# Expert numbers loaded by two, and attention's last steps in an order of their own

## The edit

The expert numbers are loaded for two steps at a time in place of 16; numbers that a later step of the engine still needs are kept, and only new ones are loaded. Steps 9 and later of an attention phase take the stages in the order of `LAST_STEPS`.

```diff
--- before.py
+++ after.py
@@ -24,7 +24,7 @@
 SLOTS = NT + E - 1
 REGION = N + P
 TAILS = 2 * E - 1
-LOADED_AT_ONCE = 16
+LOADED_AT_ONCE = 2
 SPARE = TAILS * P
 ROW = 2 * D + 4
 EPS_LN, EPS_LA = 1e-5, 1e-6
@@ -114,15 +114,19 @@
 
     def __init__(self, nc, w, engine, lags):
         self.nc, self.w, self.engine, self.lags = nc, w, engine, lags
+        self.of_slot, self.loaded = {}, 0
 
     def load(self, i, n):
-        lo, hi = max(i - max(self.lags), 0), min(i + n - min(self.lags), SLOTS)
+
+        lo, hi = self.loaded, min(i + n - min(self.lags), SLOTS)
         if lo >= hi:
             return
         _, values = self.nc.values_load_multi_w_load_instructions(
             self.w["expert"][0:1, lo:hi], engines=[self.engine], min_val=0, max_val=E - 1,
             skip_runtime_bounds_check_because="an expert is a sum of E - 1 values that are 0 or 1")
-        self.of_slot = dict(zip(range(lo, hi), values))
+        self.of_slot = {t: self.of_slot[t] for t in range(max(i - max(self.lags), 0), lo)}
+        self.of_slot.update(zip(range(lo, hi), values))
+        self.loaded = hi
 
     def of(self, t):
         return self.of_slot[t]
@@ -279,12 +283,21 @@
 
     AT_STEP_1 = {ACT_ORDER[0]: [("normalise", 0), ("turned", 0), ("queries", 0)], DVE_ORDER[0]: [("products", 0)],
                  PE_ORDER[0]: [("turn", 0), ("queries", 0), ("keys", 0), ("scores", 1)], POOL_ORDER[0]: []}
+    LAST_STEPS = {
+        ACT_ORDER[0]: [("outputs", 2), ("turned_scores", 1), ("scored", 1), ("logarithm", 3), ("scale", 3), ("centre", 3),
+                       ("ranks", 4), ("turned_z", 3)],
+        DVE_ORDER[0]: [("place", 5), ("where", 5), ("weigh2", 2), ("weigh3", 2), ("residual", 3), ("statistics", 3),
+                       ("aggregate", 3), ("best", 4), ("tied", 4), ("shifts", 3), ("ranked", 4), ("first", 4),
+                       ("counts", 5), ("chosen", 4)],
+        PE_ORDER[0]: [("combine", 3), ("total0", 2), ("total1", 2), ("total2", 2), ("total3", 2), ("turn_z", 4),
+                      ("scores", 1), ("scores_back", 1), ("rank", 4)], POOL_ORDER[0]: []}
 
     def sequence(order):
 
         steps = NJ + max(lag for _, lag in order) + BEHIND
         second = AT_STEP_1[order[0]] + [entry for entry in order if entry not in AT_STEP_1[order[0]]]
-        return [(name, i - lag) for i in range(steps) for name, lag in (second if i == 1 else order)
+        last = LAST_STEPS[order[0]] + [entry for entry in order if entry not in LAST_STEPS[order[0]]]
+        return [(name, i - lag) for i in range(steps) for name, lag in (second if i == 1 else last if i > NJ else order)
                 if 0 <= i - lag < SCORED.get(name, NJ)]
 
     def issued(order, earlier, stage, i):
```

## The computation

```python
def _mha(x, Wqkv, bqkv, Wo, bo):
    ...
    scores = jnp.einsum('bhqd,bhkd->bhqk', q, k) * (1.0 / np.sqrt(hd))
    att = jax.nn.softmax(scores, axis=-1)
    o = jnp.einsum('bhqk,bhkd->bhqd', att, v)
    ...

def _moe(x, Wg, W1, b1, W2, b2):
    logits = xf @ Wg.T
    idx = jnp.argmax(logits, axis=-1)
    for e in range(E):
        m = (idx == e)[:, None].astype(xf.dtype)
        h = jax.nn.relu(xf @ W1[e] + b1[e])
        out = out + m * (h @ W2[e] + b2[e])

y = _layer_norm(x + _mha(x, Wqkv, bqkv, Wo, bo), g1, be1)
z = _layer_norm(y + _moe(y, Wg, W1, b1, W2, b2), g2, be2)

x = x + 0.5 * _L0_ffn_ref(_layernorm(x, axis=-1), ...)
x = x + _L0_attn_ref(_layernorm(x, axis=-1), ...)
x = x + 0.5 * _L0_ffn_ref(_layernorm(x, axis=-1), ...)
```

## Where the time went without the edit

| | before |
|---|---|
| time, median of 3 runs (lowest, highest) | 568.19 us (567.53, 569.22) |
| profiled execution: its time, its span | 567.83 us, 566.0 us |
| TensorE matmul busy | 474.5 us (84%) |
| VectorE busy | 441.7 us (78%) |
| ScalarE busy | 360.6 us (64%) |
| GpSimd busy | 300.8 us (53%) |
| mean granted TensorE clock | 0.934 |

### Its profile

The page is one execution under the profiler, slowest core; times in us unless marked ns, Lnnn a source line. Parts: engine busy times, 40 slices in busy tenths (PEclk is TensorE's granted clock), DMA queues, the critical chain, the costliest instruction groups (busy, mean ns, idle before and its releaser), DMA issues.

```text
span 566.0 us, 14012 instructions
## 1 busy us (share of the span) xinstructions
PE 474.5 (84%) x3576; PEld 376.3 (66%) x3576; DVE 441.7 (78%) x1467; ACT 360.6 (64%) x1139; POOL 300.8 (53%) x306
## 2 busy tenths in 40 slices
PE   5599986499799955899999999889998658979994
PEld 4477664399699853465655666547766448979994
DVE  6989996338487874699999999889998435758786
ACT  5367756258587854777667776547775508668883
POOL 1413765704244453899888899423366551424444
PEclk9899999599989996999999999989999669989998
DMA  9800112553233015000000000000012155313301
GB/s 284 352 5 11 59 55 79 163 163 98 61 85 98 30 43 148 2 2 1 1 2 2 2 1 1 2 1 2 30 50 76 68 165 153 101 57 87 90 30 39
DMA packets 27037, 38.17 MB, mean 67 GB/s; under 512 B 4192, under 2 KB 22624, under 8 KB 26432
## 3 DMA queue, kind: packets, MB, share of 16 engines
q1 hardware_dynamic: 20560, 21.58, 12.8%
q0 software_dynamic: 5568, 13.64, 6.9%
q10 hardware_dynamic: 832, 2.05, 1.4%
HBM read 23.63 MB, written 16.69 MB: 71 GB/s over the span
## 4 chain that ended last, share of the span: by engine, by line
PE 45%; DVE 23%; issue 14%; ACT 9%; DMA 3%; POOL 2%; ACTq 2%; DVEq 2%; POOLq 0%; SPq 0%
PE e_h L928 9%; PE e_o L939 9%; DVE a_prod L427 5%; PE la_bank_qkv L1315 3%; PE la_bank_sumB L1306 2%; PE la_bank_sumA L1306 2%; PE la_bank_sumC L1306 2%; DVE la_prod L1104 2%; DVE e_hb L955 2%; DVE a_stats L492 2%; ACT a_n L614 2%; PE la_bank_cross L1342 2%; DVE a_ranked L520 2%; ACTq L122 2%; DVE a_weighted L475 1%
## 5 line engine op out<-in xcount | busy, mean ns | idle before, releaser
L405 POOL DMA_INDIRECT rows_sorted<-w_rows,a_where x64 | 61.9, 967 | 54.6 <-DVE a_where L555 39.6
L928 PE MATMUL e_h<-e_yT,e_w 128*128 128x128 f32 x624 | 85.3, 281 | 4.9 <-DVE e_hb L955 4.9
L939 PE MATMUL e_o<-w_w,e_hT 128*128 x624 | 84.9, 281 | 0.0
L928 PEld LDWEIGHTS e_h<-e_yT,e_w 128*128 128x128 f32 x624 | 77.9, 196 | 5.8 <-issue 5.8
L939 PEld LDWEIGHTS e_o<-w_w,e_hT 128*128 128x128 f32 x624 | 78.3, 197 | 0.0
L1189 POOL TENSOR_TENSOR la_kv<-la_relu,w_values 128x1152 f32<-128x1152 f32 x32 | 69.5, 2173 | 7.7 <-ACT la_relu L1258 7.7
L869 POOL DMA_INDIRECT out<-e_out,e_rows x39 | 37.4, 958 | 62.9 <-DVE e_out L991 59.6
L955 DVE TENSOR_TENSOR e_hb<-e_h,w_late 128x512 f32<-128x512 f32 x78 | 53.9, 691 | 21.6 <-PE e_h L928 21.4
L869 POOL DMA_INDIRECT rows_x<-e_out,e_rows x39 | 37.2, 954 | 62.0 <-DVE e_out L991 61.1
L885 ACT ACTIVATE e_w<-w_w 128x512 f32 x78 | 48.1, 616 | 13.9 <-issue 12.5
L896 ACT ACTIVATE e_hT<-e_hb 128x512 f32<-128x512 f32 x78 | 48.6, 623 | 5.3 <-DVE e_hb L955 3.0
(11 more groups left out here) (155 smaller groups left out, 1214.9 us busy)
## 6 DMA issues: line engine op xcount, KB each, us to landing
e_rows<-rows_sorted SPq DMA_DIRECT2D x78, 130.0 KB, 2.2
w_w<-in_w SPq DMA_DIRECT2D x2, 2048.0 KB, 12.8
w_rows<-in_x SPq DMA_DIRECT2D x8, 256.0 KB, 5.4
w_rows<-rows_x SPq DMA_DIRECT2D x7, 256.0 KB, 4.5
rows_sorted<-in_tails ACTq DMA_DIRECT2D x8, 130.0 KB, 3.8
rows_sorted<-in_tails SPq DMA_DIRECT2D x8, 130.0 KB, 4.2
rows_sorted<-w_rows,a_where POOLq DMA_INDIRECT x64
rows_sorted<-in_tails SPq DMA_DIRECT2D x1, 910.0 KB, 5.6
```

The lines of the kernel that those rows point to most:

```text
L405: pool.indirect_dma_start(dram["sorted"], bass.IndirectOffsetOnAxis(ap=where[:, j * S + s:j * S + s + 1], axis=0), rows[:, s, j, :], None) ...
L928: last = pe.matmul(pH[u % 2][:, k * P:(k + 1) * P], w1[u % 2][:, k * P:(k + 1) * P], yT[u % 4][:, :], start=True, stop=True)
L939: last = pe.matmul(pO[u % 2][:, 0:D], hT[u % 2][:, k * P:(k + 1) * P], w["w2"][:, bass.ds(e * DF + k * D, D)], start=False, stop=(k == NC ...
```

## Timing with the edit

Change in run time: -2.9%.

| | before | after |
|---|---|---|
| median (lowest, highest) of 4 runs each, same chip | 567.86 us (566.19, 569.22) | 551.96 us (549.72, 552.35) |
| ratio, 95% interval | | 0.9713 (0.9676 to 0.9751) |
| profiled execution, its span | 566.0 us | 550.4 us |
| granted TensorE clock, mean | 0.934 | 0.929 |

The account below looks back on a forecast made before the run. The prediction took TensorE to bound the two expert phases. From 568.2 us it subtracted 19.4 for the stalls and added 2 for reads, with zero for the order: 550.8, rounded to 550.5 us, range 543 to 560.

Parts of the forecast that it names:

- The two stalls: Expert phases, steps 16 and 32: TensorE starves during blocked reads; removing this gains 9.7 us a phase, 19.4 us in all.
- 2 us back for reads that don't quite fit: Expert phases: ScalarE's slot margin is 0.05 us and pairs come in lumps, so 1 us a phase is charged.
- Zero for the new order: Ahead of the expert phases: possible 1 to 2 us delay in the first, about 1 to 2 us gain in the second; counted zero.
- strongest way to the other side: Expert phases: pairs of reads hide behind nothing, costing 34 us against 19.4, so 583 us; chance of slower 0.05.

## Afterwards

### Why the prediction was right on the whole, and wrong on the order

The main cause of the 15.9 us gain: the expert numbers are read in pairs, and a pair's 0.5 us vanishes behind work already issued, while blocks of 9 to 18 numbers had held up ScalarE and VectorE for 2.0 to 4.2 us and left TensorE, which bounds the expert phases, without input. With the reads by two alone and the old order the kernel took 547.96 us against 567.7; each expert phase fell from 89.6 and 91.0 us to 80.3. With the order alone it took 570.55 us. The length of the block decides: a phase took 80.3 us with 2 at a time, 81.1 with 4, 86.8 with 8, each with 39 numbers on every engine, and about 90.3 with 16, where VectorE reads 43.

**The two stalls, 9.7 us a phase.** The prediction counted the matmuls that were missing against the steady rate around the two later blocks of reads in a phase, and took ScalarE's and VectorE's reads for the reason: 19.4 us for both phases. Measured: 9.2 and 10.7 us, 19.9 us together. This step held, and the count took in two things that its reason left out. TensorE's own block of reads left 0.68 us of the 4.57 us of gaps from 140 to 162 us. And behind the third gap TensorE's clock fell: the granted clock was 0.56 from 156.36 to 160.06 us, which cost some 1.6 us. The clock also makes the two phases differ. In the second phase the gaps of the same step add up to 4.20 us, but the granted clock was 0.84 over 22 us (490 to 512 us) in place of 0.92 (140 to 162 us), and 126 matmuls ran in place of 138. With the order alone it was the first phase that had the lower clock and took 91.0 us.

**2 us back for reads that don't quite fit.** Mis-sized: nothing came back in the steady stretch. The argument was an average, one number a slot (a slot is 128 rows with one expert) against 0.24 us of idle time on ScalarE and 0.35 us on VectorE. It took ScalarE's price, 0.195 us a number, from the 3.12 us that the chain of waits shows; the whole block took 3.57 us, or 0.22 us a number, and in pairs a number takes 0.25 us, more than the idle time. Still nothing was lost. What hides a pair is more local: VectorE's reads start while the instructions ahead of them run. In the kernel before, the read block began at 150.32 us, 0.64 us ahead of the end of the sum (e_a, to 150.96). The Trainium skill ("Advanced Engine Details and Errata", section "Sequencer and Instruction Queues") says that a sequencer pushes engine instructions into a queue and executes control instructions itself; the trace agrees in that the 0.64 us of reading overlapped with executed instructions. Behind the block there was no such overlap: the next instruction, the centring, uses no expert number and still began only when the reads were done. What is longer than the overlap stays visible on VectorE, 0.43 us with four at a time. Even this cost TensorE nothing in 70 us. A likely reason, not tested by itself, is that TensorE sets a slot's 2.0 us and the loop between VectorE and ScalarE, once late, repeats in less: after ScalarE's read block of the kernel before, VectorE's bias additions start 1.88 us apart (146.32, 148.20).

**Zero for the new order.** This is the step that failed. The prediction set a delay of 1 to 2 us ahead of the first expert phase against a gain of 1 to 2 us ahead of the second. The delay was 0.6 us in the changed kernel and 1.9 us with the order alone. The gain didn't come: measured was a loss of 2.0 us, and of 1.2 us with the order alone. It was expected because the scatters end last in attention 2, and the new order brings their row numbers forward. It does so only for group 4. GpSimd then waited 2.88 and 2.62 us for groups 5 and 6, where it had waited 2.73 and 2.75 us for groups 4 and 5, and its last scatter ended 30.5 us behind the row numbers of group 3, against 30.3 us before. The reason had been named, but only for the first attention: turning z (the attention's normalised output), and with it logits, ranking and the number of slots, stands behind 16 matmuls of totals. Counted from the first scatter of group 3 in attention 1, it starts after 6.5 us, and after 2.7 us when it is put first. With only that put first again, the last scatter of attention 2 ended after 27.9 us. The experts of the slots were ready for their last cast 26.5 us behind that scatter in attention 1, and 27.1 us behind the row numbers of group 3 in attention 2; before it was 26.8 and 28.1 us, with the change 27.4 and 29.7 us. The kernel with that one edit took 546.53 us, 0.9665 of the kernel before beside it, against 0.9713 with the change.

In attention 2 a second thing weighed in. The filler, 40 matmuls that keep TensorE busy ahead of the first slot, starts when the experts are known, and must end before that slot. It took 6.28 us in the kernel before, and the rows arrived 0.74 us behind it, so the scatters did end last. After the change it started 1.5 us later, counted from the same row numbers, and took 7.68 us: now it, not the rows, sets the first slot. The granted clock was 0.50 (1.2 GHz) in its first 3.2 us in both; in the 3 us behind them it was 0.99 before, and in the 4.5 us behind them 0.66 after, so the rise to 2.4 GHz came later. The Trainium skill ("TensorE: Matmul & The Clock Gate", Part 1) has the moment of the rise vary with no change in the kernel; the filler agrees, as the same 40 matmuls took 6.20 to 7.69 us in the traces. So part of the 2.0 us is chance.

The net came out near by luck, because the errors cancelled: 0.5 us more from the stalls and 2 us not given back, against 2.6 us lost ahead of the slots, 0.4 us at the start and 1.3 us in a stretch that the change doesn't touch. (The forecast's own sum was 550.8 us, written down as 550.5.) The same stretch, from the end of expert phase 1 to the row numbers of group 3 in attention 2, took 223.6 to 228.4 us in traces of kernels with the same code there, so 1.3 us is no finding.

The forecast's strongest way to the other side, that pairs hide behind nothing and add 34 us, was refuted by the steady stretch: 626 to 627 matmuls in 70 us with reads by two, against 551 before.

### What to carry to other kernels

Read registers in short blocks: two or four numbers at a time (0.5 and 1.0 us) cost TensorE next to nothing here, while blocks of 3.57 and 4.18 us left it idle for 1.69 and 2.20 us, one after the other, and then at a lower clock. Look for a block on every engine that reads, since each engine's block stands in the chain at a time of its own. Before a stage is moved to the front of an in-order queue, ask which chain that leads to the next phase now stands behind it; here early row numbers of one group bought GpSimd nothing, while z's turning, pushed behind 16 matmuls, set the time. And filler matmuls that start on a computed value become part of the critical chain once their input is later than the data that they are to bridge.

### What the runs showed of the hardware that was not expected

- A number read costs 0.22 to 0.24 us in long blocks (3.58 us for 16 on ScalarE, 4.18 us for 18 on VectorE, the longest reads of the kernel before) and 0.25 to 0.26 us in pairs. TensorE's reads are shorter in blocks: 1.12 us for 16 and at most 1.33 us in the kernel before, but 0.54 us for a pair.
- TensorE's granted clock fell to 0.56 for 3.7 us after gaps of 1.69, 0.68 and 2.20 us within 13 us. It stayed at 1.00 with reads by eight, whose gaps were at most 1.04 us.
- 0.43 us of VectorE idle time in every fourth slot, and as many blocks of reads on ScalarE, cost TensorE nothing in 70 us; 1.48 us in every eighth slot cost 53 matmuls, 5.9 us at its rate of 9.0 a us.
- Expert phases without a fall of the clock repeat within 0.2 us between traces (80.2 to 80.4 us with pairs), those with 16 at a time took 89.6 or 91.0 us, while the linear attention with its surroundings varies by 4.8 us. The spread of the whole (562.8 to 571.1 us in the kernel before) comes from there at least in part.
